# Eight-core attention and feed-forward chain: softmax sums from ones columns, two score batches, 32-column repeated operands, and a new order of the work behind the experts

### Which function is being tuned?

```python
x = x + L0_xattn(ctx, layernorm(x))      # sparse adjacency: top 76 of 256 similarities per token
x = x + L0_ffn(layernorm(x))             # 16 experts, gate/up/down of 256, router picks 4 of 16
# L1 cross attention, 16 heads of 16, causal
q = layernorm(x) @ Wq.T;  k, v = split(ctx @ Wkv.T)
attn = softmax(where(causal, q_h @ k_h.T / sqrt(16), -max))
x = x + concat(attn @ v_h) @ Wout.T
# L1 chain on the last token, then a gate over all tokens
u = layernorm(x)                         # without gain
t = layernorm_in(u)[:, -1] @ agg_w + agg_b
for _ in range(4):
    t = t + gelu(layernorm_pn(t) @ d1_w + d1_b) @ d2_w + d2_b      # 256 -> 1024 -> 256
y = u + sigmoid(u @ gate_w + gate_b) * (t @ bc_w + bc_b)
x = x + layernorm_out(y)
```

### Which lines change?

- Each head's values get a 17th column of ones (64 in the high half, 0 in the low half), so that the values matmul also yields the softmax sum; the exponentials no longer write `accum_out`. The value dimension is stored value-major, with the weights permuted to match.
- Scores run in two batches of four pairs in place of four batches of 3, 2, 2 and 1, and need only the high half of the queries for their first two terms.
- Moving operands of one or two columns in the last thread are repeated to 32 columns.
- `norm_sums` takes 4 columns against the high weights and 2 against the low: 40 matmuls in place of 60.
- The two groups of three `keep_warm` matmuls ahead of the adjacency matmuls (`warm_rounds(8, 10, 3)`) are taken out.
- The orders of all engines are new; `x3_start` is parted in two, and several PSUM banks are reassigned.

```diff
         "pe": (
-            "masks.0 last_query x2_turn own_q_high last_scores own_q_low norm_sums last_shift scores.0 last_values masks.1 scores.1 "
-            "last_project masks.2 scores.2 aggregate turn.0 masks.3 scores.3 turn.1 first.0 turn.2 turn.3 values.0 second.0 turn.4 "
-            "turn.5 values.1 first.1 turn.6 values.2 turn.7 values.3 second.1 values.4 values.5 values.6 values.7 first.2 x3_start "
-            "own_turn own_x3T second.2 own_x3 first.3 gates bias second.3 broadcast "),
+            "masks.0 x2_turn own_q_high own_q_low last_query scores.0 norm_sums last_scores masks.1 scores.1 last_shift turn.0 "
+            "last_values turn.1 turn.2 last_project turn.3 x3_start turn.4 aggregate turn.5 turn.6 values.0 first.0 turn.7 values.1 "
+            "values.2 second.0 values.3 values.4 first.1 bias values.5 second.1 values.6 values.7 first.2 x3T_start own_turn "
+            "second.2 own_x3T first.3 own_x3 second.3 gates broadcast "),
...
-        batches = [range(0, 3), range(3, 5), range(5, 7), range(7, 8)]
+        batches = [range(0, 4), range(4, 8)]
...
-            warm_rounds(8, 10, 3)
...
+        def repeated(ap, n=2 * REP):
+            return ap.broadcast_to([P, n]) if len(ap.shape) == 2 and ap.shape[-1] == 1 else ap.unsqueeze(1).broadcast_to([P, REP, 2])
...
                 for m in range(ms):
                     for kt in range(kts):
-                        mm = pe.matmul(bank[7][:, at + 2 * m:at + 2 * m + 2], chain(name, 0, kt, m, width), src[:, kt, 0:2],
+                        mm = pe.matmul(bank[7][:, at + 2 * REP * m:at + 2 * REP * (m + 1)], chain(name, 0, kt, m, width), repeated(src[:, kt, 0:2]),
                                        start=False, stop=(m == ms - 1 and kt == kts - 1))
...
-                        mm = pe.matmul(bank[4][:, hd * HD:(hd + 1) * HD], pT[:, pp, hd, kt, :], vals[:, vp, kt, hd * HD:(hd + 1) * HD],
+                        mm = pe.matmul(bank[4][:, hd * VW:(hd + 1) * VW], pT[:, pp, hd, kt, :],
+                                       vals[:, vp, kt, :].rearrange("p (v h) -> p h v", h=NH)[:, hd, :],
                                        start=(n == 0), stop=(n == len(terms) - 1))
...
                     act.activation(pr[:, hd, :], scores_bank(j)[:, hd % 2 * SEQ:(hd % 2 + 1) * SEQ], ACT.Exp, scale=osc[:, 0:1],
-                                   bias=nb[:, hd:hd + 1], accum_out=ls[:, hd:hd + 1]).then_inc(p_exp, 1)
+                                   bias=nb[:, hd:hd + 1]).then_inc(p_exp, 1)
```

More of the change, by code:

```diff
@@ L51 @@
 LAG = 4
+VW = HD + 1
+REP = 16
 WIDE = 7
 NSTAGE = 4
-PACK = {"identsel": TC, "othersel": TC, "mask": SEQ, "parity": 2, "hmask2": KT * NH, "headrows": D, "pick": NE, "rbias": NE,
+PACK = {"identsel": TC, "othersel": TC, "mask": SEQ, "parity": 2, "hmask2": KT * NH, "hmask3": NH, "pick": NE, "rbias": NE,
         "rw": KT * (NE + 1), "gub": NE * 4, "bdown": D, "in_gamma": KT, "in_beta": KT, "pn_gamma": KT, "pn_beta": KT,
@@ L78, in orders @@
         "pe": (
-            "masks.0 last_query x2_turn own_q_high last_scores own_q_low norm_sums last_shift scores.0 last_values masks.1 scores.1 "
[3 rows of a table removed]
[4 rows of a table added]
         "act": (
-            "own_x own_q last_exps exps.0 exps.1 exps.2 exps.3 exps.4 exps.5 turn.0 exps.6 exps.7 turn.1 gelu_table turn.2 gelu.0 "
-            "turn.3 turn.4 turn.5 turn.6 turn.7 gelu.1 own_turn x3T_out gelu.2 x3_mean gates gelu.3 "),
+            "own_x own_q exps.0 exps.1 exps.2 exps.3 last_exps turn.0 exps.4 exps.5 exps.6 exps.7 turn.1 turn.2 turn.3 gelu_table "
+            "turn.4 turn.5 turn.6 gelu.0 turn.7 gelu.1 gelu.2 own_turn x3T_out gelu.3 x3_mean gates "),
         "dve": (
-            "last_x own_x last_x_low last_variance last_query own_x_low own_stats last_max own_q norm_constants last_lows own_scale "
[5 rows of a table removed]
+            "last_x own_x last_x_low own_x_low own_stats own_q last_variance last_query maxima.0 maxima.1 own_scale shifts.0 "
[4 rows of a table added]
+            "own_norm_out second.3 logits "),
         "pool": (
-            "last_power own_scale power.1 power.2 power.3 power.4 own_power.0 power.5 x3_beta "),
+            "last_power own_scale power.1 power.2 power.3 power.4 power.5 own_power.0 x3_beta "),
     }
@@ L166, in chip_program @@
         kT, k16, q16 = sb("kT", [P, KT, SEQ]), sb("k16", [P, 2, KT, SEQ], F16), sb("q16", [P, 2, KT, P], F16)
-        vals = sb("vals", [P, 2, 2, D], F16)
+        vals = sb("vals", [P, 2, 2, NH * VW], F16)
         val64 = sb("val64", [P, 2, D])
@@ L171, in chip_program @@
         pl, pl16 = sb("pl", [P, 2, NH]), sb("pl16", [P, 2, 2, NH], F16)
-        rl, rm, om, oc = sb("rl", [P, NH]), sb("rm", [P, KT, NH]), sb("om", [P, KT, NH]), sb("oc", [P, KT])
+        rl, rm, om, oc = sb("rl", [P, NH]), sb("rm", [P, NH]), sb("om", [P, KT, NH]), sb("oc", [P, KT])
         id64, logps = sb("id64", [P, P]), sb("logps", [P, 1])
-        mx, nb, ls, rs = sb("mx", [P, NH]), sb("nb", [P, NH]), sb("ls", [P, NH]), sb("rs", [P, NH])
+        mx, nb, rs = sb("mx", [P, NH]), sb("nb", [P, NH]), sb("rs", [P, NH])
         flat = slots[:, :, :].rearrange("p e c -> p (e c)")
@@ L309, in chip_program @@
         NP = NH // 2
-        batches = [range(0, 3), range(3, 5), range(5, 7), range(7, 8)]
+        batches = [range(0, 4), range(4, 8)]
         def scores_bank(j):
-            return bank[(0, 1, 2, 3, 4, 0, 1, 2)[j]]
+            return bank[(0, 1, 2, 3, 5, 4, 0, 1)[j]]
         def turn_bank(j):
-            return bank[(3, 0, 1, 2)[j % 4]]
+            return bank[(2, 3, 5, 0)[j % 4]]
         run_order = orders()
@@ L574, in masks @@
                 for j in batches[b]:
-                    if j == 3:
+                    if j == 4:
                         pe.wait_ge(norm_read, 1)
-                    elif j == 4:
+                    elif j == 5:
                         pe.wait_ge(q_ready, 1)
-                    elif j >= 5:
-                        pe.wait_ge(p_exp, 2 * (j - 5) + 2)
+                    elif j >= 6:
+                        pe.wait_ge(p_exp, 2 * (j - 6) + 2)
                     pe.matmul(scores_bank(j)[:, :], identb[:, :], over(maskb[:, :]), start=True, stop=False)
+            mean_at, square_at = slice(300, 300 + 2 * REP), slice(340, 340 + 2 * REP)
             def moments_high(n):
@@ L589, in moments_high @@
                 for kt in range(KT):
-                    pe.matmul(bank[6][:, 300:301], ones16[:, :], tp[:, 0, kt:kt + 1], start=(kt == 0), stop=False)
+                    pe.matmul(bank[6][:, mean_at], ones16[:, :], repeated(tp[:, 0, kt:kt + 1]), start=(kt == 0), stop=False)
                 for kt in range(KT):
-                    pe.matmul(bank[6][:, 301:302], tp[:, 0, kt:kt + 1].broadcast_to([P, P]), tp[:, 0, kt:kt + 1], start=False, stop=False)
+                    pe.matmul(bank[6][:, square_at], tp[:, 0, kt:kt + 1].broadcast_to([P, P]), repeated(tp[:, 0, kt:kt + 1]), start=False, stop=False)
             def moments_low(n):
@@ L597, in moments_low, with column_at @@
                 for kt in range(KT):
-                    pe.matmul(bank[6][:, 300:301], ones16[:, :], tp[:, 1, kt:kt + 1], start=False, stop=False)
+                    pe.matmul(bank[6][:, mean_at], ones16[:, :], repeated(tp[:, 1, kt:kt + 1]), start=False, stop=False)
                 for kt in range(KT):
                     for a_, b_ in ((0, 1), (1, 0)):
-                        mm = pe.matmul(bank[6][:, 301:302], tp[:, a_, kt:kt + 1].broadcast_to([P, P]), tp[:, b_, kt:kt + 1],
+                        mm = pe.matmul(bank[6][:, square_at], tp[:, a_, kt:kt + 1].broadcast_to([P, P]), repeated(tp[:, b_, kt:kt + 1]),
                                        start=False, stop=(kt == KT - 1 and b_ == 0))
                 mm.then_inc(c_mean, 1)
+            def column_at(m):
+                return slice(384 + 2 * REP * m, 384 + 2 * REP * (m + 1))
             def column_high(name, src, first=True):
@@ L609, in column_high @@
                         for m in range(KT):
-                            pe.matmul(bank[7][:, 310 + m:311 + m], chain(name, wp, kt, m), src[:, 0, kt:kt + 1],
+                            pe.matmul(bank[7][:, column_at(m)], chain(name, wp, kt, m), repeated(src[:, 0, kt:kt + 1]),
                                       start=(first and wp == 1 and kt == m == 0), stop=False)
@@ L615, in column_low @@
                     for m in range(KT):
-                        mm = pe.matmul(bank[7][:, 310 + m:311 + m], chain(name, 0, kt, m), src[:, 1, kt:kt + 1],
+                        mm = pe.matmul(bank[7][:, column_at(m)], chain(name, 0, kt, m), repeated(src[:, 1, kt:kt + 1]),
                                        start=False, stop=(kt == m == KT - 1))
@@ L687, in last_project @@
                 pe.wait_ge(last_part, last_part_of("sums_read"))
-                pe.matmul(bank[7][:, 310:310 + KT], ident, l64[:, :], start=True, stop=False)
```

(98 more changed lines are left out.)

20 lines of the change are left out of this document (10 added, 10 removed), and 9 rows, old and new, of the table text.

### Where does the old version spend its time?

The page is one execution under the profiler, slowest core; times in us unless marked ns, Lnnn a source line. Parts: engine busy times, 40 slices in busy tenths (PEclk is TensorE's granted clock), DMA queues, the critical chain, the costliest instruction groups (busy, mean ns, idle before and its releaser), DMA issues. The chain is left out here.

```text
span 127.9 us, 3156 instructions; the slowest of 8 cores (124.6 to 127.9 us)
## 1 busy us (share of the span) xinstructions
PE 115.4 (90%) x1216; PEld 93.6 (73%) x1216; DVE 82.8 (65%) x297; ACT 65.3 (51%) x168; POOL 27.1 (21%) x48
## 2 busy tenths in 40 slices
PE   6899999899999999999999999997889999869920
PEld 1469546588799999999999885341879997846700
DVE  0199996257659999998778174969467661253261
ACT  4221929946996668756866212776993310210100
POOL 3120795990001850000000030001100101013001
PEclk9999999999999999999999996555555555555555
DMA  3799999999999999553500000000000000000001
GB/s 101 128 286 304 309 340 343 344 340 317 331 339 346 344 350 351 178 188 85 168 1 0 0 5 0 0 5 0 0 0 5 3 5 0 5 0 0 0 0 41
DMA packets 4991, 17.78 MB, mean 139 GB/s; under 512 B 689, under 2 KB 1074, under 8 KB 4978
## 3 DMA queue, kind: packets, MB, share of 16 engines
q1 hardware_dynamic: 4978, 17.60, 42.6%
HBM read 17.47 MB, written 0.13 MB: 138 GB/s over the span
## 5 line engine op out<-in xcount | busy, mean ns | idle before, releaser
L514 PE MATMUL bank<-xn,slots 128*128 128x129 f32 x192 | 23.6, 276 | 0.3 <-DVE xn L1178 0.3
L514 PEld LDWEIGHTS bank<-xn,slots 128*128 128x128 f32 x192 | 22.4, 191 | 0.4 <-issue 0.4
L532 PE MATMUL bank<-h,slots 128*128 128x129 f32 x88 | 11.5, 276 | 0.0
L1000 ACT ACTIVATE slots<-bank,nb,osc 128x256 f32<-128x256 f32 x16 | 8.8, 567 | 4.3 <-DVE nb L1450 4.3
L914 ACT ACTIVATE g<-bank,gb 128x129 f32<-128x129 f32 x24 | 7.5, 362 | 6.8 <-PE bank L514 6.8
L532 PEld LDWEIGHTS bank<-h,slots 128*128 128x128 f32 x88 | 10.5, 191 | 0.2 <-DVE h L1242 0.2
L367 PE MATMUL bank<-ones 128*128 128x512 f16 x24 | 9.3, 540 | 1.2 <-POOL mhalf L1045 1.2
L1063 POOL TENSOR_TENSOR slots<-slots 128x1536 f16<-128x1536 f32 x3 | 9.3, 3103 | 1.6 <-ACT slots L868 1.6
L730 PE MATMUL bank<-pack,slots 128*128 128x128 f32 x32 | 8.3, 427 | 1.3 <-ACT slots L1000 1.2
L1123 POOL TENSOR_TENSOR crstd<-cvar,mhalf 128x1 f32<-128x1 f32 x5 | 2.7, 548 | 29.0 <-DVE cvar L1323 19.0
L1247 DVE SCALAR_TENSOR_TENSOR chain<-stage,chain 128x512 f16<-128x512 f32 x10 | 6.7, 688 | 2.6 <-ACT chain L954 2.6
(11 more groups left out here) (327 smaller groups left out, 255.3 us busy)
## 6 DMA issues: line engine op xcount, KB each, us to landing
slots<-in_experts SPq DMA_DIRECT2D x16, 768.0 KB, 18.9
stage<-in_chain SPq DMA_DIRECT2D x10, 256.0 KB, 3.7
pack<-in_pack SPq DMA_DIRECT2D x1, 605.0 KB, 8.8
cw<-in_cw SPq DMA_DIRECT2D x1, 512.0 KB, 13.5
late<-in_late SPq DMA_DIRECT2D x1, 384.0 KB
bcw<-in_bcw SPq DMA_DIRECT2D x1, 256.0 KB
ctx<-in_ctx SPq DMA_DIRECT2D x1, 192.5 KB, 2.6
xT<-in_xT SPq DMA_DIRECT2D x1, 129.0 KB, 2.4
```

The source lines that it names most:

```text
L514: mm = pe.matmul(o, w32(e, which, kt, m), x[:, kt, :], start=(kt == 0), stop=(kt == KT - 1))
L532: mm = pe.matmul(o, w32(e, 2, kt, m), h[e % RING][:, kt, :], start=False, stop=(last and m == kt == KT - 1))
L1000: act.activation(pr[:, hd, :], scores_bank(j)[:, hd % 2 * SEQ:(hd % 2 + 1) * SEQ], ACT.Exp, scale=osc[:, 0:1], bias=nb[:, hd:hd + 1], accu ...
```

### How fast was the old version?

| | before |
|---|---|
| time, median of 3 (us) | 130.06 (129.96 to 130.39) |
| profiled execution, own time / span of slowest core (us) | 130.78 / 127.9 |
| spans of the eight cores (us) | 124.6 to 127.9 |
| TensorE busy | 115.4 us, 90% |
| VectorE / ScalarE / GpSimd busy | 65% / 51% / 21% |
| granted clock, mean of a core | 0.786 to 0.832 |

### Faster or slower?

The edit saved 9.7% of the run time.

The changed kernel takes 117.6 us, 0.903 of the kernel before (95% interval 0.898 to 0.909), so 12.6 us less than 130.2 us.

The account below looks back on a forecast made before the run. The prediction took TensorE as the limit ahead of and behind the experts; 1.3 (constants) + 2.9 (scores) + 1.3 (gaps and order) + 2.0 (clock) = 7.5 us, so 130.1 becomes 122.6 us, range 118.5 to 126.0.

Parts of the forecast that it names:

- gaps and order: Behind the experts: with scores ready in two blocks ScalarE idles less and transposes start earlier; counted as 1.3 us.
- 2.9 us for two batches of scores fewer: Behind the experts: two score batches in place of four remove two of 1.46 us, 2.9 us of TensorE at half clock.
- 3.2 us of accumulator reads, counted within the rest: Behind the experts: ScalarE loses 16 reads of 0.2 us, about 3.2 us, with no separate term as TensorE is otherwise the limit.
- 1.3 us for the constants taken out ahead of the experts: Ahead of the adjacency matmuls: removing six constants brings everything behind forward by about 1.3 us, if the clock stays up.
- 2.0 us for the clock from the repeats: Late in the run: repeated columns keep the array busier, the clock can return and speed transposes, gates, broadcast; estimated 2.0 us.
- The way to the other side: At the experts' start: clock falls without constants, float32 matmuls at half speed, 32 columns paced slower; 131 us; slower 0.04.

### Why was the prediction right in direction and too small?

The main cause is the order. With all else of the change kept and the old order put back on all engines, the kernel takes 128.0 us in place of 117.6 us; the order is worth 10.4 us of the 12.6 us. The prediction gave "gaps and order" 1.3 us. That is the step that failed.

The shares don't add up to the whole, as each was measured with the rest in place: order 10.4 us, repeats 2.6 us, accumulator reads 1.2 us make 14.2 us. Counted from the other end, the kernel before with the repeats alone took 126.0 us, so all the rest together, the order among it, is worth 8.4 us there; the new order alone on the kernel before was not run.

- **The 1.3 us of gaps and order.** The prediction took TensorE for the limit behind the experts and summed its work. TensorE was nearly full there, but full in an order that made the path long: with fixed orders, a step waits for all that stands ahead of it. The chain's four steps took 9.0, 7.3, 10.3 and 6.1 us before and take 4.1, 5.0, 4.4 and 4.8 us after. The clock is the smaller part of that: with the repeats taken back, the slowest core stood at 0.50 through all four steps, as in the kernel before, and they took 19.9 us in place of 32.7 us. Two halves of it were measured apart. With only the old end put back (attention output, projection and gate logits ahead of the chain's own sums) the kernel took 122.0 us, 4.4 us more, and a sum ready at 105.8 us was read at 107.5 us. With only the old front put back it took 123.2 us in a single run, about 5.6 us more; its exponentials ended at 92.6 us in place of 86.3 us. The trace of the kernel before shows this kind of wait too: in the last step the sums were complete at 115.67 us (115.11 + 0.56) and first read at 118.09 us, behind the gate logits in VectorE's order. The prediction's sum left such waits out.

```profile
115.11 0.56 PE L820 MATMUL bank<-gp,chain 128*128 128x2 f16 x16
...
117.69 0.48 DVE L1494 SCALAR_TENSOR_TENSOR slots<-bank,trstd,late 128x256 f32<-128x256 f32 x1 [1.97 <-PE bank L792]
118.09 0.16 DVE L1395 TENSOR_REDUCE y<-bank 128x8 f32<-128x16 f32 x1
```

- **2.9 us for two batches of scores fewer.** Not paid as a term of its own. The score matmuls' busy time fell from 5.8 us (four batches, mostly at the half clock) to 1.7 us (two at the full clock), but under the old order the kernel with two batches, ones columns, shorter norm sums and repeats took 128.0 us, 2 us more than the kernel before with the repeats alone (126.0 us). A batch of four takes banks that the first exponentials still read, and TensorE waited 1.67 us there with the last token's projection behind it. Lengthening the first batch from 0.85 to 1.29 us in the new order changed nothing (117.6 us). TensorE was not what ended last in that stretch: ScalarE, with the exponentials, was busy without a gap from 80 to 84 us and TensorE for 3.05 of the 4.00 us. How the new order would do with the old four batches was not tried.
- **3.2 us of accumulator reads, counted within the rest.** With them put back the kernel took 118.8 us: 1.2 us. Right to discount them.
- **1.3 us for the constants taken out ahead of the experts.** Zero: with them put back the kernel took 117.6 us. The adjacency did start 1.0 us earlier, but GpSimd is busy until 27.6 us with low halves of expert weights and computes the reciprocal deviations only then. TensorE's next step starts at 28.7 us in the changed kernel, behind a wait for them, and started at 29.1 us before. The prediction let everything behind move forward with the adjacency; it had read VectorE and TensorE there, and not GpSimd.
- **2.0 us for the clock from the repeats.** About right: 2.6 us with the repeats taken back alone (120.2 us), 4.1 us with them added to the kernel before (126.0 us). Their mechanism held as well: the chain's matmuls kept their pace with 32 columns. Sixteen weight loads with their matmuls took 0.50 us with 2 columns and 0.50 to 0.52 us with 32 at the half clock, and 0.47 us with 32 at the full clock; with the first load's own 0.10 us taken off, that is 25 to 28 ns each. The Trainium skill, "TensorE: Matmul & The Clock Gate", section "Wait — 56ns, not 53.3ns?", says that starts never come closer than about 25 ns however small the matmul is; the trace agrees, with these 25 to 28 ns.
- **The way to the other side**, a clock lost at the start of the experts, did not come: no core of the changed kernel was below 1.00 between 20 and 76 us.

What stays open is how the front's share splits between the clock and the wait. In the changed kernel seven of eight cores have the full clock to 84 us. With the old order or the old front put back, every core is down to 0.50 to 0.73 in the mean from 80 to 84 us, so clock and wait come together there. In the kernel before, the fall comes between 76 and 85 us, by core. That TensorE at half clock is not fatal by itself is shown by the run without repeats, in which the slowest core stands at 0.50 from 88 to 108 us and the kernel loses 2.6 us.

### What carries over to other kernels?

Where engines run fixed orders and two dependent threads share them, don't sum an engine's work: follow one thread from step to step, compare each step with the shortest one, and for each long step find the row between "ready" and "read". A busy engine proves only that it has work, not that it has the right work next. And before a gain ahead of a join is counted, read every engine that feeds the join, the quiet one too.

### What did the runs show of the hardware?

- TensorE fully busy, with a stream in which matmuls of 2 columns mixed with larger ones, did not win back the clock. Without repeats the slowest core was 4.00 of 4.00 us busy in each stretch of 4 us between 88 and 108 us and stayed at 0.50. With 32 columns in their place, at the same pace, all cores of the changed kernel, and all of the kernel before with repeats alone, stood at 1.00 from 104 to 108 us. It was not so everywhere: with the old order put back on the changed kernel, two of eight cores stood at 0.64 and 0.72 in that stretch.
- Score matmuls on free rows of the array did not wait for earlier ones on busy rows. With six matmuls of two pairs placed ahead of six of two other pairs, the second batch of twelve took 0.84 us, as long as with four pairs interleaved (0.83 us). In the first batch, where TensorE waits in between for the low half of the queries, it took 1.29 us in place of 0.85.
